# Attention-weighted sums on VectorE: the product read straight from PSUM, three steps a group apart

### What is the reference?

```python
h = (x @ Wg.T).reshape(N, H, C)                  # H = 4 heads, C = 32
...
coeff = ex / (denom[dst] + 1e-16)
msg = h[src] * coeff[:, :, None]
out = jax.ops.segment_sum(msg, dst, num_segments=N)
out = out.reshape(N, H * C) + bias_g
out = leaky(out, 0.01) @ W2.T + b2
```

### What was edited?

VectorE multiplies the loaded rows by the spread coefficients as they stand in PSUM. GpSimd's `products`, ScalarE's `coefficients`, the tiles `co_r` and the semaphore `coef` fall away, and `spread` waits for the product of two groups before in place of the copy. VectorE's order in the loop becomes: product of group g, scan of group g-1, leaky step of group g-2.

```diff
@@ -330,7 +330,7 @@
         GCN = loop_sems("gcn", "var dev norm h diag turned chained delta kept")
         GAT = loop_sems("gat", "var dev taken norm h hT hTs hh kept logits")
         MAPS = loop_sems("maps", "step ranked counted signed")
-        GATSUM = loop_sems("gatsum", "spread coef h chained biased z delta kept")
+        GATSUM = loop_sems("gatsum", "spread h chained biased z delta kept")
         HYP = loop_sems("hyp", "var dev taken norm h turned chained he hes")
         HYPSUM = loop_sems("hypsum", "onehot placed turned chained delta kept at atT atTs fc fcs w ws wide")
         TP = loop_sems("tp", "taken var dev norm h hT hTs e feat turned chained delta kept")
@@ -780,13 +780,6 @@
             stage_end(pool, 3)
             stage_end(pool, 4)
 
-            def products(G):
-                pool.wait_ge(GATSUM["coef"], G.g + 1)
-                h_in.wait(pool, "GATSUM", G)
-                if G.from_(2):
-                    pool.wait_ge(GATSUM["chained"], G.g - 1)
-                g_.tensor_tensor(h_r[G.slot], in_r[G.place], co_r[G.place], ALU.mult).then_inc(GATSUM["h"], 1)
-            for_groups(pool, products)
             stage_end(pool, 5)
             every_group(gathers("HYP", d1_dram, [idx["run_d"]], HYP["taken"], D, in_r))
             stage_end(pool, 6)
@@ -1033,7 +1026,7 @@
             def spread(G):
                 h_in.wait(pe, "GATSUM", G)
                 if G.from_(2):
-                    pe.wait_ge(GATSUM["coef"], G.g - 1)
+                    pe.wait_ge(GATSUM["h"], G.g - 1)
                 T.matmul(bank[G.slot][:, :], heads_b[:, :], part_r[G.place][0:3 * H, :], start=True, stop=True
                          ).then_inc(GATSUM["spread"], 1)
 
@@ -1424,14 +1417,7 @@
                 act.wait_ge(GATSUM["kept"], G.g + 1)
                 act.dma_start(runs_of(d1_dram, G), t4(dl_r[G.slot][:, 0:512])).then_inc(d1_stored.of(G), 16)
 
-            def coefficients(G):
-                act.wait_ge(GATSUM["spread"], G.g + 1)
-                if G.from_(UNROLL):
-                    act.wait_ge(GATSUM["h"], G.g - (UNROLL - 1))
-                S_.copy(co_r[G.place], bank[G.slot][:, :]).then_inc(GATSUM["coef"], 1)
-
-            def body(G):
-                coefficients(G)
+            def body(G):
                 if G.from_(2):
                     biased(G.before(2))
                 if G.from_(4):
@@ -2075,6 +2061,13 @@
             stage_end(dve, 4)
 
 
+            def product(G):
+                dve.wait_ge(GATSUM["spread"], G.g + 1)
+                h_in.wait(dve, "GATSUM", G)
+                if G.from_(2):
+                    dve.wait_ge(GATSUM["chained"], G.g - 1)
+                V.tensor_tensor(h_r[G.slot], in_r[G.place], bank[G.slot][:, :], ALU.mult).then_inc(GATSUM["h"], 1)
+
             def chain_products(G):
                 flags_at.wait(dve, "GATSUM", G)
                 dve.wait_ge(GATSUM["h"], G.g + 1)
@@ -2093,10 +2086,14 @@
                                        ).then_inc(GATSUM["z"], 1)
 
             def body(G):
-                chain_products(G)
+                product(G)
                 if G.from_(1):
-                    leaky(G.before())
+                    chain_products(G.before())
+                if G.from_(2):
+                    leaky(G.before(2))
             for_groups(dve, body)
+            chain_products(group(NG - 1))
+            leaky(group(NG - 2))
             leaky(group(NG - 1))
             dve.wait_ge(GATSUM["z"], NG)
 
```

### Where does the old version spend its time?

One profiled execution on the slowest core, in us unless ns is written; L12 is line 12 of the kernel. 1 busy time (PEld: TensorE's weight loads), 2 busy tenths in 40 slices (PEclk: granted clock), 3 DMA queues, 4 the chain that ended last, 5 costly groups with the idle time before them and its releaser, 6 DMA issues.

```text
span 3283.2 us, 39195 instructions
## 1 busy us (share of the span) xinstructions
PE 1725.3 (53%) x7779; PEld 1276.3 (39%) x7779; DVE 1930.4 (59%) x6186; ACT 1078.9 (33%) x2956; POOL 2419.0 (74%) x2038
## 2 busy tenths in 40 slices
PE   0344004888812555564484335777676745555553
PEld 0343003777710212221363333555454435545453
DVE  5885446887812555555896775433333357666664
ACT  0332004675612444443354554222222222121210
POOL 4477687788887777773366775888888878888887
PEclk9865556998955877666555555666767677776676
DMA  7699996355642222221463554655655556555554
GB/s 171 189 314 358 341 356 183 74 62 83 116 38 53 80 79 79 80 79 55 136 216 113 130 129 105 126 114 114 115 113 113 110 122 130 114 116 113 113 116 73
DMA packets 423455, 436.96 MB, mean 133 GB/s; under 512 B 55330, under 2 KB 348883, under 8 KB 423061
## 3 DMA queue, kind: packets, MB, share of 16 engines
q0 software_dynamic: 128576, 130.98, 25.5%
q1 hardware_dynamic: 237472, 240.03, 23.8%
q10 hardware_dynamic: 57336, 65.24, 6.9%
HBM read 248.75 MB, written 187.31 MB: 133 GB/s over the span
## 4 chain that ended last, share of the span: by engine, by line
POOL 30%; issue 11%; DVE 5%; PE 4%; ACT 2%; DMA 1%; ACTq 1%; DVEq 0%; SPq 0%; POOLq 0%
POOL out_dram L717 18%; POOL work L703 12%; DVE work L2092 2%; PE bank L934 1%; ACT work L1316 1%; PE bank L1029 1%; DVE work L1896 0%; DMA work<-he,idx_last_s 0%; PE bank L1107 0%; ACT work L1417 0%; DVE work L2129 0%; DVE work L2130 0%; PE bank L1093 0%; DVE work L2128 0%; PE bank L1037 0%
## 5 line engine op out<-in xcount | busy, mean ns | idle before, releaser
L1896 DVE TENSOR_TENSOR_SCAN work<-work,bank 128x512 f32<-128x512 bf16 (+1 forms) x294 | 364.0, 1264 | 318.5 <-PE bank L934 290.1
L717 POOL DMA_INDIRECT out_dram<-work,idx_add_s x196 | 312.4, 1594 | 65.2 <-issue 57.6
L717 POOL DMA_INDIRECT out_dram<-big,idx_add_s x196 | 310.4, 1584 | 62.4 <-issue 54.5
L717 POOL DMA_INDIRECT out_dram<-big,idx_add_d x196 | 312.3, 1593 | 59.7 <-issue 59.1
L1309 ACT ACTIVATE work<-work,eps_col 128x4 f32<-128x4 f32 (+1 forms) x196 | 58.5, 298 | 734.0 <-DVE work L1872 733.9
L703 POOL DMA_INDIRECT big<-x_by_edge,idx_e_s x196 | 215.1, 1098 | 74.6 <-issue 59.4
L993 PE MATMUL bank<-ident,work 128*128 128x128 f32 x392 | 88.2, 399 | 332.6 <-ACT work L1316 332.6
L934 PE MATMUL bank<-ident,work 128*128 128x128 f32 x392 | 103.5, 415 | 297.5 <-ACT work L1316 171.7
L1316 ACT ACTIVATE work<-work 128x128 f32<-128x128 f32 x588 | 236.7, 480 | 50.7 <-DVE work L1891 50.7
L703 POOL DMA_INDIRECT work<-he,idx_last_s x196 | 191.4, 977 | 75.7 <-issue 59.4
L703 POOL DMA_INDIRECT work<-d,idx_run_d x196 | 188.2, 960 | 75.4 <-issue 59.4
(11 more groups left out here) (362 smaller groups left out, 5381.6 us busy)
## 6 DMA issues: line engine op xcount, KB each, us to landing
out_dram<-work SPq DMA_DIRECT2D x57, 726.0 KB, 9.0
work<-in_x_dram SPq DMA_DIRECT2D x57, 704.0 KB, 10.2
edge_w<-work SPq DMA_DIRECT2D x49, 512.0 KB, 2.7
work<-edge_w ACTq DMA_DIRECT2D x49, 512.0 KB, 3.8
work<-flags_src SPq DMA_DIRECT2D x98, 128.0 KB
gat_h<-work SPq DMA_DIRECT2D x49, 256.0 KB
work<-flags_dst SPq DMA_DIRECT2D x98, 128.0 KB
work<-gat_h SPq DMA_DIRECT2D x49, 256.0 KB
```

The source lines that it names most:

```text
L717: g_.indirect_dma_start(table[:, :], bass.IndirectOffsetOnAxis(ap=of[:, at_:at_ + 1], axis=0), row, None, compute_op=ALU.add).then_inc(add ...
L1896: return V.tensor_tensor_scan(to, flag_b[G.place][rows, :], of, before if G.from_(1) else 0.0, ALU.mult, ALU.add)
```

### How long did it take before?

| | |
|---|---|
| time, median of 3 | 3288.9 us (3285.91 to 3291.98) |
| the profiled execution: time, span | 3285.04 us, 3283.2 us |
| mean granted TensorE clock | 0.68 |
| busy share PE, DVE, ACT, POOL | 53%, 59%, 33%, 74% |
| stage GATSUM | about 1590 to 1749 us of the span |
| busy in 1650 to 1680 us: PE, DVE, ACT, POOL | 25.59, 28.20, 16.68, 20.39 us |
| granted clock and DMA share there | 0.50, 0.72 |

### Faster or slower?

The edit saved 0.67% of the run time.

The changed kernel takes 3268.7 us (median of 4 runs, 3262.28 to 3271.17) against 3289.11 us: 20.4 us less. The ratio is 0.9933 (22.0 us), with a 95% interval of 0.9921 to 0.9946, which is 17.8 to 26.0 us.

A forecast was written before the change was run, and what follows sets the result against it. The prediction took VectorE to set the pace of the weighted sums, with TensorE becoming nearly equal: from 3.00 to 2.70 us a group, times 48, saves 14.4 us, from 3289.11 to 3274 us, range 3267 to 3284.

The forecast's parts named there:

- VectorE's 2.68 us a group: Weighted sums, after the change: product 0.68, scan 1.28 and leaky step 0.72 us add up to VectorE's time per group.
- the 2.70 us expected: Weighted sums: expected time per group after the change, with VectorE and TensorE coupled and small latencies between them.
- Because the three operations are a group apart, the 0.20 us wait goes: VectorE in the weighted sums: the new order removes the 0.20 us before the next scan may start.
- TensorE an equal: Weighted sums: four products of 2.07 us together and the spread at 0.58 us make 2.65 us a group.
- At the clock granted now: Condition on TensorE's 2.65 us a group in the weighted sums: its granted clock stays as before the change.
- The prediction's side remark: Weighted sums: if density raised TensorE's clock, VectorE alone would hold and the gain would grow to about 17 us.
- the forecast's risk: Loads landing 1.3 us later than their room: 3.1 us a group again, 3293 us; 0.10 within 0.2%, 0.03 slower.
- the forecast's room: Loads in the weighted sums: an estimated 4.2 us available, since the scan that frees the flags is a group later.
- The 3.7 us from issue to use: Loads in the weighted sums: time the coefficients took before the change, set against some 4.2 us of room.
- Start and tail stayed alike: Ends of the weighted sums: no change, as the first scan waits for two products instead of one, each shorter.
- Nothing absorbs this: End of the weighted sums: every engine waits there, so the whole 14.4 us reaches the kernel's time.
- The mis-sized term: Weighted sums before the change: 3.00 us a group on average, taken from the leaky steps over 48 groups.

### Why was the prediction right, and where it was off?

The forecast was 3274 us, faster, by 14.4 us in one stage, the weighted sums; measured were 3268.7 us and 20.4 us less. That lies 1.7 us inside the stated range of 3267 to 3284 us. The mechanism was right; several terms of its sum were off and cancelled.

**The main cause, shown.** Before the change VectorE set the pace of the weighted sums, one group of 512 edges every 3.05 us, and GpSimd's product stood in its way. With the product left out and nothing else moved, the leaky step fell from 1.69 to 0.75 us and the kernel from 3290.6 to 3266.1 us. With a GpSimd operation added to the changed kernel the scan grew from 1.28 to 1.73 us, and the time from 3268.7 to 3282.7 us. Before, the scan ended at 1663.98, GpSimd's product at 1665.03 and the leaky step, begun at 1663.90, only at 1665.59. So VectorE stood behind GpSimd for about 1 us a group; on VectorE the same product takes 0.69 us.

What this made of VectorE's own cycle, with no wait for another engine: the leaky step is 0.96 us shorter, the product adds 0.69 us, and the gaps between the three operations are 0.34 us less, 3.09 to 2.48 us in all. Of these 0.61 us, 0.21 came back as waits in the measured pace of 2.69 us; the pace before was 3.05 us and not 3.09, as some groups lacked a wait of 0.20 us between leaky step and scan. That leaves the 0.36 us by which the pace fell.

The Trainium skill, page "SBUF — State Buffer", section "Who interferes with whom", says that a VectorE instruction with two SBUF inputs contends with a GpSimd instruction that reads SBUF, that one with a single SBUF input does not, and that the port pair the two share is an exclusive lock. The runs agree: beside a GpSimd product the scan and the leaky step, each with two operands in SBUF, stretched, and the product with one operand in PSUM stayed at 0.68 us. The stretched scan ended 1.07 to 1.08 us after GpSimd's operation, 0.2 us less than the 1.28 us that it takes alone.

**Reading PSUM straight: right to count the copy out, its worth unnamed.** The prediction only said that the copy goes. With ScalarE's copy kept, and the product on VectorE reading it, the kernel took 3281.2 us: the product waited 30.2 us in all for the copy, and 12.5 of the 20.4 us were lost.

**VectorE's 2.68 us a group: too long as a sum.** The step added three durations, 0.68 + 1.28 + 0.72. An instruction that needs nothing of the one before it starts 0.05 to 0.09 us before that one's record ends, and the cycle without a stop is 2.48 us (leaky step at 1661.17, next at 1663.65). The measured 2.69 contains waits for the spread. That the 2.70 us expected came out is partly luck: 0.20 us too much in VectorE's own sum, 0.21 us of waits not in it.

**"Because the three operations are a group apart, the 0.20 us wait goes": the wait went, but not for that reason.** It goes because the product stands between leaky step and scan, in any order. With product and scan of the same group back to back, a new wait of 0.16 us made VectorE's own cycle 2.62 us instead of 2.48. Even so the pace was 2.60 us and the time 3264.6 us, not slower than with the steps apart.

**TensorE an equal: not refuted.** In the changed kernel TensorE was busy 27.9 us of 30, and 9.98 us of 10 from 1670 to 1680 us. Its four products by W2 and the spread, 2.07 + 0.60 us, are more than VectorE's 2.48. In the kernel before with GpSimd's product left out it was busy 29.5 us of 30 at a pace of 2.59 us. With half of its products by W2 left out the pace only fell from 2.69 to 2.65 us, and 3269.8 us was measured; but there the spread waited some 30 us for its coefficients, so the loads took TensorE's place. "At the clock granted now" did not hold throughout: the clock was granted 0.50 from 1620 to 1650 us and 0.56 from 1650 to 1680 us. The prediction's side remark, that a gain of about 17 us follows if VectorE alone holds, does not follow from its own terms: (3.00 - 2.68) x 48 is 15.4 us.

**The loads, the forecast's risk: real, and closer than the forecast's room.** The 3.7 us from issue to use was that of the stage's first load. After the start, the spreads that waited for their coefficients began 4.0 to 5.1 us after these were asked for, against an estimated room of 4.2, as here 4.28 us:

```profile
1664.92 0.35 SPq L483 DMA_DIRECT2D work<-gat_coefficients  x1
...
1669.20 0.39 PE L1030 MATMUL bank<-work,heads_b 12*128 12x512 bf16 x1 [0.86 <-DMA work<-gat_coefficients]
```

Such waits came to 10 us in all beyond the stage's first. The scan comes a group later and frees the flags' place later, and the coefficients are asked for behind the flags. With the flags asked for last the waits for coefficients nearly vanished and the pace fell by 0.07 us, but the time (3267.7 us) doesn't show it. VectorE, TensorE and the loads lie close together now; what share of the last 0.2 us over VectorE's own 2.48 each has stays open.

**Start, tail and barrier.** Start and tail stayed alike, as forecast: from the first spread to the first scan 2.8 us before and 2.6 after, from the last scan to the next stage's first gather 15.2 us in both. "Nothing absorbs this" holds up to the barrier only: 18.5 us were gained by then, and the whole traced executions differ by 16.3 us.

**The size.** The mis-sized term is the pace before. 3.00 us was taken from the first and last leaky step; the first one starts late in the filling pipeline (1600.7 us, 4.5 us after the first scan) and the last follows the one before it closely, both of which shorten the quotient. From the first scan to the last it was 146.2 us and not 48 x 3.00 = 144.0, 2.2 us more, and the new pace of 2.69 instead of 2.70 gives 0.6 us: they bring 14.4 to 17.2 us. Of the rest of the 20.4 us, 1.1 us came before the stage in the traces; the remainder is not located, and the interval of the ratio alone is 8 us wide. It was not pursued.

### What carries over to other kernels?

When an instruction runs long beside another engine, compare the ends: if it ends a fixed time after the other engine's, as here, the two take turns, and work on the "free" engine is in truth in the busy engine's row. Moving it over pays if the busy engine does it in less than it stood waiting (0.69 against 0.97 us here), and most if one operand can be read from PSUM where it already lies, which takes a copy out of the loop as well. Take a pace from the operation that runs evenly through the stage, not from one that starts late and ends bunched.

### What did the runs show of the hardware?

A VectorE instruction that waits for the one right before it costs more than its place in the queue: the scan started 0.77 us after the start of its own group's product (0.68 us), but 0.61 us after another group's (0.69 us), and before the change 0.20 us after the end of the leaky step it waited for. The Trainium skill, page "VectorE: DVE Perf Modes", section "The DRAIN you can't avoid", reports that eight copies took the same time with a semaphore after each as with one at the end. For a neighbour whose result is waited for these traces differ: the wait costs 0.16 us between product and scan, and what is measured decides.

TensorE's clock rose in stretches of the changed kernel, which it never did in the windows of the stage before. The view by windows of 10 us of the changed kernel:

```profile
1650.00:1660.00 10.00, 9.55 (x33) 6.63 (x33) 9.23 (x13) 4.78 (x8) 0.00 (x0) 0.50 0.79 242
1660.00:1670.00 10.00, 8.40 (x35) 6.04 (x35) 9.64 (x13) 4.47 (x8) 0.00 (x0) 0.67 0.86 239
1670.00:1680.00 10.00, 9.98 (x36) 7.28 (x36) 9.45 (x12) 3.98 (x8) 0.00 (x0) 0.50 0.80 260
```

TensorE was busy 9.55 us of 10 ahead of the rise, and the clock was back at 0.50 after it with the engine busy 9.98 us of 10; from 1630 to 1640 us it had been busy 9.61 us of 10 and the next window stayed at 0.50. Before the change it was busy 25.59 us of 30, and the granted clock stayed at 0.50. What decides is not shown. In such a spell of the changed kernel a group's four products by W2 take 1.16 instead of 2.08 us:

```profile
1667.18 1.16 PE L1022 MATMUL bank<-w_W2T,work 128*128 128x128 f32 x8 [0.30 <-DVE work L2085]
```

That is the step from 1.2 to 2.4 GHz. What the rise brought here is not known by itself: with half of those products left out, at a clock of 0.50 throughout the stage, the kernel took 3269.8 us, no less than the changed kernel's 3268.7, but the loads held it then.
